# Relational passes with three bf16 terms a row: one bf16 product of 385 columns a tile in place of an fp32 product of 129

## What was changed

The table rows are no longer 132 fp32 numbers (528 bytes) but three bf16 terms of 128 each (768 bytes), whose sum is the fp32 value: high is the value rounded to bf16, mid the rounded rest, low what is left. The prologue and the end of pass 1 make the terms on VectorE; where the rows themselves are wanted (root product), VectorE adds them up again. The one-hot is written in bf16. In place of 5 fp32 products of 129 columns a step there are 5 bf16 products of 385 columns (mid, low, high, count) into a whole PSUM bank. VectorE then takes high and count into the running sum as before, and adds mid and low in two more instructions, each waiting for the one ahead. The ring's rows grow from 528 to 776 bytes, the column of ones being set once in it.

```diff
-    htab = [nc.dram_tensor(f"htab{k}", (QT * TN, W), F32, kind="Internal").ap() for k in range(2)]
+    htab = [nc.dram_tensor(f"htab{k}", (QT * TN, TERMS), BF16, kind="Internal").ap() for k in range(2)]
...
-            rows = sbuf(stack, f"{name}_g", [P, QSLOTS * G * W])
+            rows = sbuf(stack, f"{name}_g", [P, QSLOTS * G * TW], BF16)
...
+                            link(v.tensor_copy(high, rows))
+                            link(v.tensor_tensor(rows, rows, high, ALU.subtract))
+                            link(v.tensor_copy(mid, rows))
+                            v.tensor_tensor(low, rows, mid, ALU.subtract).then_inc(s_split, 1)
...
-                onehot = [sbuf(st, f"{name}_oh{k}", [P, G * KW]) for k in range(QLOOK)]
+                onehot = [sbuf(st, f"{name}_oh{k}", [P, OHW], BF16) for k in range(QLOOK)]
...
+                                if first:
+                                    v.tensor_tensor(rest, terms[odd][:, MID:MID + D], terms[odd][:, LOWER:LOWER + D], ALU.add).then_inc(s_c, 1)
...
+                                if first:
+                                    v.tensor_tensor(own, rest, terms[odd][:, HIGH:HIGH + D], ALU.add).then_inc(s_c, 1)
...
                                     v.scalar_tensor_tensor(acc[k][:, :], acc[(k - 1) % ALOOK][:, :], cont[0:KW, ds(s, 1)], pg[bank(c, k)],
-                                                           ALU.mult, ALU.add).then_inc(s_acc, 1)
+                                                           ALU.mult, ALU.add).then_inc(s_term, 1)
+                                    for n, at in enumerate((MID, LOWER)):
+                                        dve.wait_ge(s_term, 2 * s + (n + 1))
+                                        v.tensor_tensor(acc[k][:, 0:D], acc[k][:, 0:D], pgw[bank(c, k)][0:KW, at:at + D],
+                                                        ALU.add).then_inc(s_acc if n else s_term, 1)
                                     match(s + QLOOK, b, count(groups[k]))
...
+                                    full = pgw[bank(c, k)]
                                     for q in range(G):
-                                        last = t.matmul(pg[bank(c, k)], onehot[b][:, q * KW:(q + 1) * KW], gath[:, ds(to + q * W, W1)],
+                                        pick_rows = onehot[b][:, q * KW:q * KW + P]
+                                        last = t.matmul(full[:, 0:TERMS + 1], pick_rows, gath[:, ds(to + q * TW, TERMS + 1)],
                                                         start=(q == 0), stop=(q == G - 1))
                                     last.then_inc(s_pe, 1)
...
+                if here and k == 6:
+                    v.tensor_copy(self.terms[odd][:, HIGH:HIGH + D], self.hn[odd][:, :]).then_inc(self.s_split, 1)
+                if here and k == 7:
+                    v.tensor_tensor(self.rest[:, :], self.hn[odd][:, :], self.terms[odd][:, HIGH:HIGH + D], ALU.subtract).then_inc(self.s_split, 1)
+                if here and k == 8:
+                    v.tensor_copy(self.terms[odd][:, MID:MID + D], self.rest[:, :]).then_inc(self.s_split, 1)
...
+                    v.tensor_tensor(self.terms[odd][:, LOWER:LOWER + D], self.rest[:, :], self.terms[odd][:, MID:MID + D],
+                                    ALU.subtract).then_inc(self.s_split, 1)
```

More of the change, by code:

```diff
@@ L21 @@
 I32 = mybir.dt.int32
+I16 = mybir.dt.int16
 ALU = mybir.AluOpType
@@ L55 @@
 W = D + H
+TERMS = 3 * D
+TW = TERMS + 4
+MID, LOWER, HIGH = 0, D, 2 * D
+UNIT = 4
 TOP = max((NT - 1) * W, (SLOTS - 1) * G * W, TILES, NT * P)
@@ L78 @@
 QPACK = 1024
-PTOP = (QSLOTS - 1) * G * W * QPACK + GROUPS
+PTOP = (QSLOTS - 1) * G * TW // UNIT * QPACK + GROUPS
+OHW = G * KW + P - KW
 XROWS = N - (QT - 1) * TN
@@ L203, in build @@
         key_f = sbuf(relational, "key", [P, TILES + G])
-        dst_f = sbuf(relational, "dst_all", [P, TILES])
+        dst_f = sbuf(relational, "dst_all", [P, TILES], I16)
         qbase = sbuf(relational, "qbase", [P, QPLANE])
-        cont = sbuf(relational, "cont", [P, QPLANE])
+        cont = sbuf(relational, "cont", [P, QPLANE], BF16)
         tabs = sbuf(relational, "tabs", [P, QPLANE], I32)
@@ L280, in pick @@
                 pool.indirect_dma_start(
-                    rows[:, (k * G + q) * W:(k * G + q + 1) * W], None, table,
+                    rows[:, (k * G + q) * TW:(k * G + q) * TW + TERMS], None, table,
                     bass.IndirectOffsetOnAxis(ap=src_i[:, g * G + q:g * G + q + 1], axis=0)).then_inc(landed[k], 16)
@@ L285, in build, with ones_of, part_of @@
         ring1 = ring_of(ring_stack, "p1")
+        def ones_of(ring):
+            return ring[0][:, :].rearrange("p (t w) -> p t w", w=TW)[:, :, TERMS:TERMS + 1]
+        def part_of(tile, first, n):
+            return tile.rearrange("p (i w) -> p i w", i=n)[:, :, first:first + D]
         def prologue():
@@ L312, in prologue @@
                 xin = [sbuf(st, f"t1_x{k}", [TN, BT * D]) for k in range(NX)]
-                hb = [sbuf(st, f"t1_h{k}", [TN, BT * W]) for k in range(NH)]
+                hb = [A_all[0:TN, 2 * CE + k * (BT * TERMS // 2):2 * CE + (k + 1) * (BT * TERMS // 2)].bitcast(BF16) for k in range(NH)]
                 stat = [sbuf(st, f"t1_st{k}", [TN, BT, nc.vector.BN_STATS_DIM]) for k in range(2)]
@@ L332, in prologue @@
                 s_st, s_var, s_std, s_rs = sem("t1_stats", True), sem("t1_variance", True), sem("t1_std", True), sem("t1_rstd", True)
-                s_hn = sem("t1_rows", True)
+                s_hn, s_split = sem("t1_rows", True), sem("t1_split", True)
                 s_out = [sem(f"t1_stored{k}", True) for k in range(NH)]
@@ L364, in _ @@
                         for b in range(NB):
-                            sp.wait_ge(s_hn, b + 1)
+                            sp.wait_ge(s_split, b + 1)
                             sp.dma_start(htab[0][b * BT * TN:(b + 1) * BT * TN, :].rearrange("(i p) w -> p i w", p=TN),
-                                         hb[b % NH][:, :].rearrange("p (i w) -> p i w", w=W)).then_inc(s_out[b % NH], 16)
+                                         hb[b % NH][:, :].rearrange("p (i w) -> p i w", w=TERMS)).then_inc(s_out[b % NH], 16)
                             if b == 3:
@@ L386, in _ @@
                         nc.gpsimd.memset(src_i[:, TILES:], 0).then_inc(s_iota, 1)
-                        for k in range(NH):
-                            nc.gpsimd.memset(hb[k][:, :], 1.0).then_inc(s_iota, 1)
+                        nc.gpsimd.memset(ones_of(ring1), 1.0).then_inc(s_iota, 1)
                         for k in range(NH):
@@ L401, in _ @@
                         link(v.memset(ones[:, :], 1.0))
-                        dve.wait_ge(s_iota, 6 + NH)
+                        dve.wait_ge(s_iota, 7)
                         link(v.tensor_scalar(ident[:, :], cols[:, :], rowid[:, 0:1], None, ALU.is_equal))
@@ L424, in inverse, with split @@
                                                    ALU.mult, ALU.mult).then_inc(s_rs, 1)
+                        def split(b):
+                            k = b % NH
+                            rows = xin[b % NX][:, :].rearrange("p (i d) -> p i d", i=BT)
+                            high, mid, low = (part_of(hb[k][:, :], at, BT) for at in (HIGH, MID, LOWER))
+                            dve.wait_ge(s_hn, b + 1)
+                            if b >= NH:
+                                dve.wait_ge(s_out[k], 16 * (b // NH))
+                            link(v.tensor_copy(high, rows))
+                            link(v.tensor_tensor(rows, rows, high, ALU.subtract))
+                            link(v.tensor_copy(mid, rows))
+                            v.tensor_tensor(low, rows, mid, ALU.subtract).then_inc(s_split, 1)
                         def last_rows():
@@ L501, in _ @@
                             inverse(b)
+                            if b >= 1:
+                                split(b - 1)
                             more(b)
+                        split(NB - 1)
                         counted(COUNTS * (NB - COUNT_AT), len(counts))
@@ L524, in load_x @@
                             if b >= NX:
-                                act.wait_ge(s_hn, b - NX + 1)
+                                act.wait_ge(s_split, b - NX + 1)
                             act.dma_start(xt[:, 0:n, :], xv[:, b * BT:b * BT + n, :]).then_inc(s_x[k], 16)
@@ L537, in rows @@
                         def rows(b):
-                            k, to = b % 2, hb[b % NH]
+                            k, to = b % 2, xin[b % NX]
                             act.wait_ge(s_rs, b + 1)
-                            if b >= NH:
-                                act.wait_ge(s_out[b % NH], 16 * (b // NH))
                             for q in range(BT):
-                                last = a.activation(to[:, q * W:q * W + D], xin[b % NX][:, q * D:(q + 1) * D], ACT.Relu,
+                                last = a.activation(to[:, q * D:(q + 1) * D], to[:, q * D:(q + 1) * D], ACT.Relu,
```

(58 more changed lines are left out.)

10 lines of the change are left out of this document (5 added, 5 removed).

## What the kernel has to compute

```
h = max(layernorm(x), 0)                          # 12500 x 128
edge_type = argmax(edge_attr[:, 16:-16], axis=1)  # 10 relations
def rgcn(h):
    seg  = dst * 10 + edge_type
    sums = segment_sum(h[src], seg)               # 400000 rows of 128 are gathered
    cnt  = segment_sum(ones, seg)
    mean = sums / max(cnt, 1)
    return einsum('nrd,rdo->no', mean, w_rel) + h @ root + b
x = x + rgcn2(relu(rgcn1(h)))
# then: layernorm, relu, attention layer over the same edges
```

## Where the time went without the edit

| | us |
|---|---|
| time, median of 3 runs (lowest, highest) | 12210.18 (12204.61, 12216.56) |
| span of the profiled execution | 15584.2 |
| TensorE busy in that span | 9888.0 (63%) |
| VectorE busy | 7693.5 (49%) |
| GpSimd busy | 8975.1 (58%) |
| DMA, mean over the span | 118 GB/s |

### Profiler output for the unedited kernel

One profiled execution on the slowest core, in us unless ns is written; L12 is line 12 of the kernel. 1 busy time (PEld: TensorE's weight loads), 2 busy tenths in 40 slices (PEclk: granted clock), 3 DMA queues, 4 the chain that ended last, 5 costly groups with the idle time before them and its releaser, 6 DMA issues. The chain is left out here.

```text
span 15584.2 us, 234541 instructions
## 1 busy us (share of the span) xinstructions
PE 9888.0 (63%) x59600; PEld 8866.2 (57%) x59600; DVE 7693.5 (49%) x17406; ACT 1836.2 (12%) x4779; POOL 8975.1 (58%) x9487
## 2 busy tenths in 40 slices
PE   3666666666666666666666666655666666666666
PEld 3555566666666555555555555554555555555555
DVE  4444344444444444434555555553555555555556
ACT  1000000000000000000000000003333333333333
POOL 4666655555555466665555555536655565565565
PEclk7777777888787777777888878777878888888888
DMA  5554344444444333333444444435666666666666
GB/s 128 117 116 103 68 85 87 87 87 88 85 88 86 69 67 68 67 69 80 86 86 86 86 85 85 84 87 160 188 178 185 184 190 186 180 192 186 180 186 190
DMA packets 1349027, 1836.55 MB, mean 118 GB/s; under 512 B 281751, under 2 KB 913264, under 8 KB 1341525
## 3 DMA queue, kind: packets, MB, share of 16 engines
q1 hardware_dynamic: 814865, 881.15, 22.6%
q0 software_dynamic: 300000, 634.20, 20.4%
q10 hardware_dynamic: 232911, 306.19, 5.9%
HBM read 1361.75 MB, written 458.67 MB: 117 GB/s over the span
## 5 line engine op out<-in xcount | busy, mean ns | idle before, releaser
L280 POOL DMA_INDIRECT p_g<-htab,src_i x6250 | 5905.3, 945 | 4397.4 <-ACTq L689 2456.7
L902 PE MATMUL p_pg<-p_g,p_oh 128*120 x33600 | 5478.1, 325 | 2080.0 <-issue 1731.4
L902 PEld LDWEIGHTS p_pg<-p_g,p_oh 128*120 128x120 f32 x33600 | 5061.6, 228 | 2465.9 <-issue 2426.0
L1275 POOL DMA_INDIRECT a_g<-xlw,src_i x3125 | 2981.6, 954 | 2125.5 <-SPq L1314 1119.6
L833 DVE SCALAR_TENSOR_TENSOR p_acc<-p_acc,cont,p_pg 120x129 f32<-120x129 f32 x3360 | 1163.6, 346 | 4820.2 <-PE p_pg L902 1842.3
L774 DVE SCALAR_TENSOR_TENSOR p_oh<-key,qbase,p_cols 128x600 f32<-128x600 f32 x3370 | 2808.0, 833 | 109.7 <-issue 55.4
L1779 PE MATMUL a_pg<-a_v,a_into 128*128 128x132 f32 x7000 | 1170.1, 326 | 1256.9 <-DVE A L1699 886.1
L1374 ACT ACTIVATE a_away<-a_dst,a_minus 128x640 f32 x727 | 602.8, 829 | 11321.5 <-issue 11109.0
L1779 PEld LDWEIGHTS a_pg<-a_v,a_into 128*128 128x128 f32 x7000 | 1060.9, 232 | 1318.9 <-issue 1233.8
L863 PE MATMUL p_pt<-ident,p_s 120*128 120x120 f32 x2100 | 383.1, 325 | 1414.5 <-DVE p_st L812 571.2
L1699 DVE TENSOR_TENSOR A<-a_pg,A 128x132 f32 x700 | 203.2, 290 | 1931.0 <-DMA x_dram<-A 1627.1
(11 more groups left out here) (233 smaller groups left out, 6660.6 us busy)
## 6 DMA issues: line engine op xcount, KB each, us to landing
a_xj<-xjw ACTq DMA_DIRECT2D x725, 330.0 KB
xjw<-a_g SPq DMA_DIRECT2D x625, 330.0 KB
partial<-p_acc SPq DMA_DIRECT2D x3360, 60.5 KB
a_dst<-in_dst_dram SPq DMA_DIRECT2D x625, 320.0 KB
p_s<-partial SPq DMA_DIRECT2D x2100, 60.5 KB
p_g<-htab,src_i POOLq DMA_INDIRECT x6250
a_g<-xlw,src_i POOLq DMA_INDIRECT x3125
a_xr<-xrw ACTq DMA_DIRECT2D x728, 66.0 KB
```

The source lines that it names most:

```text
L280: pool.indirect_dma_start(rows[:, (k * G + q) * W:(k * G + q + 1) * W], None, table, bass.IndirectOffsetOnAxis(ap=src_i[:, g * G + q:g * G ...
L902: last = t.matmul(pg[bank(c, k)], onehot[b][:, q * KW:(q + 1) * KW], gath[:, ds(to + q * W, W1)], start=(q == 0), stop=(q == G - 1))
L1275: pool.indirect_dma_start(gbuf[k][:, q * W:(q + 1) * W], None, xlw, bass.IndirectOffsetOnAxis(ap=src_i[:, (SLOTS * i + k) * G + q:(SLOTS * ...
```

## Expected

No engine was taken as full before; VectorE was to pace the relational passes after, at 2.15 to 2.2 us a step against 2.3. About 450 us saved less perhaps 50 gave 12,210 - 400 = 11,810 us, range 11,000 to 12,750.

## Measured

Run time went up by 6.3%.

| | us |
|---|---|
| after, median of 4 runs (lowest, highest) | 12983.8 (12975.1, 12992.6) |
| before, median of 4 runs (lowest, highest) | 12210.61 (12204.61, 12216.56) |
| ratio after to before, 95% interval | 1.0634 [1.0621, 1.0647] |
| span of the profiled execution after | 12990.8 |

A forecast was written before the change was run, and what follows sets the result against it.

The forecast's parts named there:

- No engine is full: Relational passes before: 2.3 us a step, 7,750 us of the timed run, with all engines partly waiting; GpSimd's gathers 1.76 us.
- Half of the issue waits: TensorE in the relational passes: with its instructions halved, about half of its waits for its own issue go.
- TensorE saves about 0.3 us a step: Products in the relational passes: halved instructions take some 0.8 to 0.9 us a step, against 1.18 before.
- The additions cost VectorE 0.56 us a step, 1,900 us in all: Both passes: two dependent additions of about 0.28 us each a step, mostly in time in which VectorE now waits.
- VectorE becomes the pacing engine at 2.15 to 2.2 us a step: Relational passes: VectorE at about 1.95 us plus remaining waits, against 2.3 now; about 450 us saved on 3360 steps.
- Splitting and larger gathers, 50 us: Prologue and gathers: splitting rows and gathering 45% more bytes give back perhaps 50 us.
- The strongest way to the other side, 12,800 us: VectorE's queue: waits stay, additions stand ahead; a third of 1,900 us on no gain; slower overall had 0.35.

## Afterwards

### Why the prediction was wrong

I forecast 11,810 us in a range of 11,000 to 12,750, faster at 0.58; the kernel takes 12,983.8. The main cause of the measured time is the two dependent additions a step on VectorE: with them alone added to the kernel before it took 12,932.9 us, and with them alone taken out of the kernel after it took 12,265.8. Two steps of the prediction failed. The gain that wasn't there, since GpSimd already set the pace, is 456 of the 1,174 us between forecast and measurement (12,265.8 - 11,810); the additions, which I expected to fit in under the new pace, are the other 718.

**"No engine is full" in the kernel before: the first step that failed.** I counted GpSimd's gathers at their busy time of 0.945 us, five to 2.69 steps, 1.76 us a step "without the pauses between them", and put the pass at 2.3 us a step. Each gather brings a pause of 0.30 us with it, so it costs 1.25 us, and five are 6.25 us or 2.32 us a step: the whole of the 2.3. Passes of 3360 steps had no slack to win. This is shown by two runs: with a fifth of the gathers left out the kernel before took 11,277.5 us with all else unchanged, and the kernel after without its additions, TensorE's work lightened, was not faster than before at all. What makes up the 1.25 us inside GpSimd and its queue, no run took apart. The Trainium skill, page Perfetto Trace Analysis, section What "DMA-bound" means, tells that a GpSimd track solid with DMA slices is time of making descriptors, not of moving data. Here the slices lasted 949 ns for rows of 768 bytes and 947 for rows of 528, which agrees; but the track was only 76% solid (756 us busy of 1000) and full all the same.

**Waits read from a trace 28% longer than the timed runs.** I scaled the span of the profiled execution of before by one factor, which gave the passes' length well (7,750 us; 7,911 measured from the start of pass 1 to the last node rows), and then took its waits for real: TensorE's for its own issue, VectorE's for stores, GpSimd's for freed slots. In a second trace of the same kernel, at the timed length, GpSimd waited 68 us for slots in place of 2,457, and TensorE 58 us for issue in the passes in place of 1,731; VectorE's 1,195 us of waits for stores were gone. Half of the issue waits "gone" was a gain of nothing. The 0.30 us pause was in the first trace too, between gathers that nobody held up, as in this line of it (start us, duration us, idle before):

```profile
7001.22 0.94 POOL L280 DMA_INDIRECT p_g<-htab,src_i  x1 [0.30 <-issue]
```

**TensorE saves about 0.3 us a step: right in size, worth nothing.** 15 products of 385 columns took 2.62 us where TensorE's granted clock was 1.00, 0.87 us a step against 1.18. TensorE only waits longer for landed groups: without the additions 1,798 us in the passes, against 1,388 before.

**The additions cost VectorE 0.56 us a step, 1,900 us in all: nearly right.** They took 287 ns each, 1,930 us, and 0.64 us a step with the waits between them. The Trainium skill, page VectorE: DVE Perf Modes, section The TRN2 errata — SBUF-src ops pay a fixed extra latency per instruction, gives an fp32 addition of N columns as (N+151)/0.96 ns, an estimate of 291 ns for 128; the trace's 287 agree.

**VectorE becomes the pacing engine at 2.15 to 2.2 us a step: right engine, wrong rate, the second step that failed.** I forecast one average for both passes, 1.95 us busy and some waits, and took most of VectorE's idle time for slack. In fact GpSimd's floor held in the rounds ahead of the node work (1,511 us in pass 1, as before), and VectorE's queue came over it only in the rounds with node work: 2,584 us in place of 2,417 in pass 1, and 2,953 in place of 2,393 in pass 2, or about 2.8 us a step. The average hid the stage that matters. In pass 2 with node work VectorE was busy for 2.27 us a step and idle for 0.64, as against 1.71 and 0.63 before: its idle time there was hardly any slack, and the additions came on top of the whole step. Even with a fifth of the gathers left out the kernel before gained only 119 of the 2,393 us of that stage. Why there was so little slack isn't shown; TensorE and VectorE hand copies of the node work to each other there, and these waits of TensorE grew from 50 to 158 us in a window of 500.

**Splitting and larger gathers, 50 us: right.** Without its additions the kernel after took 57 us more than the kernel before. The prologue grew by 35 us; the gathers by nothing that can be seen.

**The strongest way to the other side, 12,800 us,** told of additions standing ahead of the waits on stores and on the node work in VectorE's in-order queue, on top of a gain of nothing. That is what happened, 184 us short, but for the waits on stores, which were in the first trace alone. The rival let a third of the additions' 1,900 us come on top; between the runs without and with them it was 718 of 1,930 us, 37%.

### What to carry to other kernels

Divide the length of a stage by the count of each engine's main instruction before calling the engine idle: 1.25 us between gathers at every place of the passes says more than a busy share of 76%. When a trace is much longer than the timed runs, take durations and shortest gaps from it but not its waits, or take another. Idle time of an engine is not slack before its waits are known to shrink: of VectorE's 0.89 us a step in pass 1 the additions took 0.50, of its 0.63 in pass 2 with node work nothing. Work moved from an engine with slack to one with slack still has to be set against the fullest engine stage by stage: here the first addition cost 220 us and the second 499, since only the stages with extra work on the same queue rose over the floor.

### What the runs showed that I had not expected

- A gather of 128 rows costs GpSimd 1.25 us with rows of 528 bytes and of 768 bytes alike, 0.30 of it a pause outside the busy time; in the second trace of before and in the one after there were 400 to 401 in each 500 us of a stretch paced by them.
- In pass 2, ahead of the node work, VectorE stands still for 4.7 us at a time before the subtractions that prepare the attention pass: 56 times and 263 us in the kernel before, 58 times and 271 us in the kernel after. The trace names no engine that it waits for. With a fifth of the gathers left out of the kernel after, these stops and VectorE's work together filled 963 of 1000 us there. From 239 to 8000 us, before and after (us in total, times, longest):

```profile
DVE local L822 <- issue: 262.8, 56, 6.1
...
DVE local L859 <- issue: 270.7, 58, 6.2
```

- TensorE's granted clock fell as its work got shorter: 0.92 to 0.82 of 2.4 GHz from 2500 to 3500 us, 0.89 to 0.76 from 6500 to 7500. At the lower of its two levels, 1.2 GHz (granted clock 0.50 from 5215 to 5220 us), after a pause, 20 products took 6.40 us, 0.32 each, against 0.175 at the higher one (granted clock 1.00 from 7006.2 to 7008.7 us); this is the timeline's line of the kernel after in pass 2:

```profile
5214.64 6.40 PE L949 MATMUL p_pg<-p_g,p_oh 128*128 x20 [8.98 <-DVE p_acc L874]
```

So in some stretches a step of the lightened TensorE takes 1.6 us, more than the fp32 one took at the high level. The Trainium skill, page TensorE: Matmul & The Clock Gate, section What's actually happening, says that the slow clock is the resting state and activity lifts it, which agrees with the pause of 8.98 us ahead of that line. It cost no time that these runs can show: without the additions the clock was 0.85 from 6500 to 7500 us, with that stage as long as before (2394.7 against 2393.0 us). Whether it adds to the 2,953 us of the kernel after was not tried by itself; the kernel before with the additions, at 0.85 there, needed 2,873 us for that stage, so up to 80 us may be the clock's or the products'.
